# Perceiver layer on one core: plain fp32 experts, gating inside the attention's output part, half-depth low query scores

**Profile.** The page is one execution under the profiler, slowest core; times in us unless marked ns, Lnnn a source line. Parts: engine busy times, 40 slices in busy tenths (PEclk is TensorE's granted clock), DMA queues, the critical chain, the costliest instruction groups (busy, mean ns, idle before and its releaser), DMA issues. The chain is left out here.

```text
span 3384.1 us, 64012 instructions
## 1 busy us (share of the span) xinstructions
PE 3105.9 (92%) x25686; PEld 2778.4 (82%) x25686; DVE 1996.9 (59%) x3501; ACT 1595.0 (47%) x3187; POOL 191.3 (6%) x102
## 2 busy tenths in 40 slices
PE   6899999999999999999999999999689599868886
PEld 5799888889888988888998898888447499758886
DVE  5355655555565555556556555555334888657774
ACT  3355555555555555555555555555312600045553
POOL 0000000000000000000000000000040500122222
PEclk9899999999999999999999999999789555768898
DMA  7311211121121122112112112110440000066663
GB/s 298 120 38 50 73 56 43 60 62 50 44 72 56 37 72 62 44 51 77 38 50 72 56 43 66 44 50 25 99 99 1 17 0 0 18 217 203 205 214 107
DMA packets 233738, 252.98 MB, mean 75 GB/s; under 512 B 21256, under 2 KB 168872, under 8 KB 233024
## 3 DMA queue, kind: packets, MB, share of 16 engines
q1 hardware_dynamic: 231968, 241.79, 23.0%
q0 software_dynamic: 1280, 4.20, 0.4%
q10 hardware_dynamic: 288, 4.19, 0.3%
HBM read 215.42 MB, written 34.70 MB: 74 GB/s over the span
## 5 line engine op out<-in xcount | busy, mean ns | idle before, releaser
L209 PE MATMUL fills<-wv_group,ctxT_hi 128*128 128x256 f32 x4096 | 794.6, 287 | 1.3 <-DVE ctxT_lo L411 0.6
L217 PE MATMUL fills<-ctxT_hi,wk_pairs 128*128 128x512 f32 x2048 | 695.1, 401 | 0.7 <-DVE keys L426 0.6
L209 PEld LDWEIGHTS fills<-wv_group,ctxT_hi 128*128 128x128 f32 x4096 | 655.8, 192 | 8.4 <-issue 3.1
L426 DVE SCALAR_TENSOR_TENSOR keys<-fills,bk,keys 64x512 fp32r<-64x512 f32 x512 | 383.5, 749 | 411.5 <-ACT keys L343 407.8
L209 PE MATMUL fills<-wv_group,ctxT_lo 128*128 128x256 f32 x2048 | 579.7, 283 | 0.0
L343 ACT ACTIVATE keys<-fills,bk 64x512 fp32r<-64x512 f32 x512 | 350.5, 685 | 415.0 <-PE fills L217 411.8
L217 PEld LDWEIGHTS fills<-ctxT_hi,wk_pairs 128*128 128x128 f32 x2048 | 387.2, 189 | 80.3 <-DVE ctxT_lo L411 1.7
L419 DVE TENSOR_TENSOR values<-fills,values 128x512 fp32r<-128x512 f32 x256 | 176.8, 691 | 426.9 <-ACT values L338 426.9
L217 PE MATMUL fills<-ctxT_lo,wk_pairs 128*128 128x512 f32 x1024 | 402.0, 393 | 0.0
L209 PEld LDWEIGHTS fills<-wv_group,ctxT_lo 128*128 128x128 f32 x2048 | 392.9, 192 | 1.9
L463 DVE TENSOR_TENSOR probsT<-probsT_ps,probsT 128x512 fp32r<-128x512 f32 x504 | 348.2, 691 | 67.5 <-ACT probsT L375 58.3
(11 more groups left out here) (231 smaller groups left out, 3824.3 us busy)
## 6 DMA issues: line engine op xcount, KB each, us to landing
e_raw<-in_L_ffn_W SPq DMA_DIRECT2D x64, 1024.0 KB, 5.4
ctx_stage<-in_ctx SPq DMA_DIRECT2D x128, 256.0 KB, 3.0
wv_group<-wv_split SPq DMA_DIRECT2D x64, 512.0 KB
wk_pairs<-wk_split SPq DMA_DIRECT2D x128, 256.0 KB, 3.2
q<-q_split SPq DMA_DIRECT2D x256, 64.0 KB, 2.7
q_split<-p_qb SPq DMA_DIRECT2D x16, 512.0 KB, 3.7
o_parts<-o_half SPq DMA_DIRECT2D x128, 64.0 KB, 1.6
a_ua<-o_parts SPq DMA_DIRECT2D x32, 256.0 KB, 7.6
```

The costliest lines, as they stand in the source:

```text
L209: last = nc.tensor.matmul(pJ[:, bank[0], 256 * k:256 * k + 256], c[:, t, s:s + P], wv[:, w, t, :], start=t + n == 0, stop=t == DT - 1 and ...
L217: last = nc.tensor.matmul(pJ[:, bank[0], :], wk[:, p, w, t, :], c[:, t, 512 * j:512 * j + 512], start=t + n == 0, stop=t == DT - 1 and n == 2)
L426: last = nc.vector.scalar_tensor_tensor(out=keys[DK:P, x, 512 * j:512 * j + 512], in0=pJ[DK * a:DK * a + DK, bk_, :], scalar=bk_sb[:, 4 * ...
```

**Timings so far.**

- median of 3 runs: 3381.97 us (3379.68 to 3383.21)
- the profiled execution: 3385.79 us, span 3384.1 us
- busy: PE 3105.9 (92%), PE weight loads 2778.4 (82%), DVE 1996.9 (59%), ACT 1595.0 (47%), POOL 191.3 (6%)
- mean granted clock of PE: 0.919 of full speed
- moved by DMA: 252.98 MB

**Computes.**

```python
scores = einsum('bshk,bthk->bhts', k, q / 8)          # cross attention
out    = einsum('bhts,bshk->bthk', softmax(scores), v) @ Wo + bo
...
for _ in range(20):                                    # self attention, log_alpha
    la = la - logsumexp(la, axis=-1); la = la - logsumexp(la, axis=-2)
...
top1 = argmax(softmax(xf @ wg)); slot = top1 * 161 + rank   # experts
buf  = zeros((8 * 161 + 1, 512)).at[slot].set(xf)
h    = gelu(eb @ W1 + b1); y = h @ W2 + b2             # W1 512x2048, W2 2048x512
out  = gathered * combine_w
```

**Change tried.**

1. Scores: the four matmuls with the hi query stay as they are. The four with the lo query have 64 rows only, the hi keys; lo query by lo keys is dropped. The keys' hi part stands in partitions 0 to 63 for even chunks and 64 to 127 for odd ones, the lo part in the other half, so the low matmuls use alternate halves of the array. `bk_sb` has 128 partitions and two DMAs.
2. Zero rows: memset (now on POOL) and the 11 DMAs stand in the Sinkhorn block.
3. Gating stands in the output part: in the loop over b normalise(b - 3) on DVE, sqrt (`deviation`) and copy on ACT, on PE gate(b - 4) ahead of project(b - 1) and x_turn(b - 3) behind it, with one PSUM bank `pX` for all turned tiles; the rest, the slot chain and the scatter follow behind project(7). Semaphore clearing and the meeting of all engines come after the scatter.
4. The first expert's weights (8 MB) are loaded by SP from the start of the output part, into buffers that hold whole experts, two of them. Expert e + 2's chunks are loaded as e's are used. The loop over the experts is written out.
5. Experts in plain fp32: one matmul of 161 columns per (f, k) in place of two; no splits, no sums. Gelu reads PSUM. `ph` and `py` have three banks each, the turns have their own two. `rows_turn` of the next expert stands behind the first down tile, `results_turn` behind the next expert's second up tile.

```diff
-        bk_sb = sb("bk", [DK, XH], F32)
+        bk_sb = sb("bk", [P, XH], F32)
...
+        def hi_rows(j):
+            return slice(DK * (j % 2), DK * (j % 2) + DK)
+
+        def lo_rows(j):
+            return hi_rows(j + 1)
...
-                    for n in range(2):
-                        last = nc.tensor.matmul(pS[:, 512 * c:512 * c + 512], q[:, i, n, :],
-                                                keys[:, i, 512 * c:512 * c + 512], start=n == 0, stop=n == 1)
+                    nc.tensor.matmul(pS[:, 512 * c:512 * c + 512], q[:, i, 0, :],
+                                     keys[:, i, 512 * c:512 * c + 512], start=True, stop=False)
+                for c in range(NCH):
+                    r = hi_rows(c)
+                    last = nc.tensor.matmul(pS[:, 512 * c:512 * c + 512], q[r, i, 1, :],
+                                            keys[r, i, 512 * c:512 * c + 512], start=False, stop=True)
...
-                    last = nc.scalar.activation(keys[0:DK, x, 512 * j:512 * j + 512], pJ[DK * a:DK * a + DK, bk_, :],
-                                                ACT.Identity, bias=bk_sb[:, 4 * g + x:4 * g + x + 1])
+                    last = nc.scalar.activation(keys[hi_rows(j), x, 512 * j:512 * j + 512], pJ[DK * a:DK * a + DK, bk_, :],
+                                                ACT.Identity, bias=bk_sb[hi_rows(j), 4 * g + x:4 * g + x + 1])
...
-                        out=keys[DK:P, x, 512 * j:512 * j + 512], in0=pJ[DK * a:DK * a + DK, bk_, :],
-                        scalar=bk_sb[:, 4 * g + x:4 * g + x + 1],
-                        in1=keys[0:DK, x, 512 * j:512 * j + 512].bitcast(F32), op0=ALU.add, op1=ALU.subtract)
+                        out=keys[lo_rows(j), x, 512 * j:512 * j + 512], in0=pJ[DK * a:DK * a + DK, bk_, :],
+                        scalar=bk_sb[hi_rows(j), 4 * g + x:4 * g + x + 1],
+                        in1=keys[hi_rows(j), x, 512 * j:512 * j + 512].bitcast(F32), op0=ALU.add, op1=ALU.subtract)
...
+                def normalise(b):
+                    dve.wait_ge(std_ready, b + 1)
+                    step(nc.vector.reciprocal(rstd[:, b:b + 1], std[:, b:b + 1]))
+                    nc.vector.tensor_scalar(xn[:, b, :], x1[:, b, :], mv[:, b, 0:1], rstd[:, b:b + 1],
+                                            ALU.subtract, ALU.mult).then_inc(normed, 1)
...
+                    if b >= 3:
+                        normalise(b - 3)
                     if b >= 2:
                         add(b - 2)
...
+                    if b >= 4:
+                        gate(b - 4)
                     if b:
                         project(b - 1)
+                    if b >= 3:
+                        x_turn(b - 3)
                 project(B - 1)
+                gate(B - 4)
+                x_turn(B - 3)
+                gate(B - 3)
+                pe.wait_ge(turned_out, B - 2)
+                nc.tensor.transpose(pX[:, 0, :], b1r[:, :], ident[:, :])
+                nc.tensor.transpose(pX[:, 1, 0:E * DT], b2r[:, :], ident[0:E * DT, 0:E * DT]).then_inc(b_turned, 1)
+                pe.wait_ge(b_out, 2)
+                x_turn(B - 2)
+                gate(B - 2)
+                x_turn(B - 1)
+                gate(B - 1)
+                pe.wait_ge(hot, 1)
+                pe.wait_ge(consts, 2)
+                flat = oh[:, :, :].rearrange("p b e -> p (b e)")
+                nc.tensor.matmul(pr.rearrange("p b e -> p (b e)"), before[:, :], flat, start=True, stop=True)
+                nc.tensor.matmul(pc.rearrange("p b e -> p (b e)"), ones[:, :], flat,
...
+                    if b >= 2:
+                        deviation(b - 2)
+                    if b >= 4:
+                        turn_out(b - 4)
...
+                def up_tile(e, f):
+                    n = NF * e + f
+                    if f == 0:
+                        pe.wait_ge(x_ready, e + 1)
+                    if f % 4 == 0:
+                        pe.wait_ge(w1_in[e % 2][f // 4], 16 * (e // 2) + 16)
+                    if n >= UB:
+                        pe.wait_ge(gelus, n - UB + 1)
+                    for k in range(DT):
+                        last = nc.tensor.matmul(ph[:, n % UB, 0:CAP], w1s[e % 2][:, k, P * f:P * f + P], xe[:, k, :],
+                                                start=k == 0, stop=k == DT - 1)
...
+                def down_tile(e, d):
+                    n = DT * e + d
+                    if n >= DB:
+                        pe.wait_ge(y_sum, n - DB + 1)
+                    for f in range(NF):
+                        if d == 0:
+                            if f % 4 == 0:
+                                pe.wait_ge(w2_in[e % 2][f // 4], 16 * (e // 2) + 16)
+                            pe.wait_ge(gelus, NF * e + f + 1)
+                        last = nc.tensor.matmul(py[:, n % DB, 0:CAP], w2s[e % 2][:, f, P * d:P * d + P], h[:, f, :],
+                                                start=f == 0, stop=f == NF - 1)
+                        if d == DT - 1 and f % 4 == 3 and f < NF - 1:
+                            last.then_inc(w2_used, 1)
+                    last.then_inc(down, 1)
...
+                rows_turn(0)
+                for e in range(E):
+                    for f in range(NF):
+                        up_tile(e, f)
+                        if f == 1 and e:
                             results_turn(e - 1)
...
+                for e in range(E):
+                    for f in range(NF):
+                        n = NF * e + f
+                        act.wait_ge(up, n + 1)
+                        nc.scalar.activation(h[:, f, :], ph[:, n % UB, 0:CAP], ACT.Gelu, bias=route.b1T[:, n:n + 1]).then_inc(gelus, 1)
+                        if f == 1 and e:
                             results_out(e - 1)
...
+                    if e:
+                        results_out(e - 1)
+                    for d in range(DT):
+                        n = DT * e + d
+                        dve.wait_ge(down, n + 1)
+                        nc.vector.tensor_scalar(yT[:, d, :], py[:, n % DB, 0:CAP], route.b2T[:, n:n + 1], None, ALU.add).then_inc(y_sum, 1)
+                        if d == 0 and e + 1 < E:
+                            rows(e + 1)```

PE's order in the cross attention around one head's scores (`scores`, from `keys` and `q`), before:

```order
L209 MATMUL fills<-wv_group,ctxT_hi 128x256
L269 MATMUL o_ps<-probsT,values 128x256 x4
L256 MATMUL probsT_ps<-ident,probs 128x128 x4
L245 MATMUL scores<-keys,q 128x512 x8
L209 MATMUL fills<-wv_group,ctxT_hi 128x256
```

More of the change, by code:

```diff
@@ L1223, in _ @@
                             products(g, a_p, r_p, c_sums)
+                @block.sync
+                def _(sp):
+                    sp.wait_ge(zeroed, 1)
+                    rows = E * CAP
+                    for r in range(0, rows, P):
+                        n = min(P, rows - r)
+                        sp.dma_start(buf[r:r + n, :], zero[0:n, :]).then_inc(zero_out, 16)
+                    sp.wait_ge(zero_out, 16 * -(-rows // P))
                 @block.scalar
@@ L1231, in _ @@
                 def _(pool):
+                    nc.gpsimd.memset(zero[:, :], 0.0).then_inc(zeroed, 1)
                     pool.wait_ge(wo_hi, 1)
@@ L1266, in _ @@
                             invert(it, NG + g, g, c_sums, c32, c_p, c_ready)
+        for n in first_weights:
+            weights.make(n)
         with ExitStack() as s6:
@@ new lines, in project @@
+                def project(b):
+                    pe.wait_ge(o_lo, b + 1)
+                    if b >= 2:
+                        pe.wait_ge(added, b - 1)
+                    for c in range(DT):
+                        for k, (m, w) in enumerate(((0, 0), (0, 1), (1, 0))):
+                            last = nc.tensor.matmul(pY[:, b % 2, :], oT[:, b % 2, m, c, :], wo_p[:, w, c, :],
+                                                    start=c + k == 0, stop=c == DT - 1 and k == 2)
+                    last.then_inc(projected, 1)
@@ L1587, in gate, with x_turn @@
+                def x_turn(t):
+                    pe.wait_ge(normed, t + 1)
+                    if t:
+                        pe.wait_ge(turned_out, t)
+                    for c in range(DT):
+                        last = nc.tensor.transpose(pX[:, c, :], xn[:, t, P * c:P * c + P], ident[:, :])
+                    last.then_inc(x_turned, 1)
                 def gate(t):
@@ new lines, in experts @@
+def experts(nc, x2, route, weights, ident, buf, ybuf, out, used):
+    es = ExitStack()
+    with es:
+        sb = lambda n, s, d, e=es: e.enter_context(nc.sbuf_tensor(n, s, d))
+        ps = lambda n, s, d, e=es: e.enter_context(nc.psum_tensor(n, s, d))
+        sem = lambda n: new_semaphore(nc, n, used)
+        w1s, w2s, w1_in, w2_in = weights.w1s, weights.w2s, weights.w1_in, weights.w2_in
+        w1_load, w2_load = weights.load1, weights.load2
+        backs = [sem(f"h_back{t}") for t in range(B)]
@@ L1694, in _ @@
+                    for c in range(FC):
+                        if e + 2 < E:
```

(12 more changed lines are left out.)

625 lines of the change are left out of this document (218 added, 407 removed).

**Effect.** Run time went down by 1.8%.

The changed kernel takes 3319.9 us (median of 4 runs, 3314.95 to 3323.82) where the kernel before takes 3380.8 on the same chip: a ratio of 0.9822, 95% interval 0.9811 to 0.9834, 61 us. The profiled execution spans 3322.1 us, against 3384.1.

The account below looks back on a forecast made before the run. PE was taken as the bound, nearly full in cross attention, with gating a chain between engines. Terms +5 +0.7 +0 +1.7 -0.7 -48.9 -1.0 = -43.2 took 3385.8 to 3342.6, less 3.8: 3339 us, range 3310 to 3390.

Parts of the forecast that it names:

- Experts, -48.9 forecast: Expert stage: eight experts in plain fp32 take 303.9 us against 352.80, ends -52 and -38.
- most of the gain is the 44.3 us of waits: Experts: PE's eight waits for DVE sums at the down part, 44.3 us, make up most of the -48.9.
- The rival that loads are not hidden: Experts: fp32 weight loads add to the matmuls, 63.5 us per expert, +225, giving 3565; chance 0.01.
- the forecast's own range: Whole kernel, cases where neighbouring low matmuls overlap: 3317 to 3366 us; chance 0.64.
- Low scores, +5 forecast: Cross attention scores: half-depth low matmuls overlap in pairs but pay for switching, 1.01 against 0.97 us per head, +5.
- the second half starts a load behind the first: Low scores: the pair's second matmul starts 0.11 us late, so the low part takes 0.60 plus 0.41 us.
- halves one after the other: Low scores: the two array halves do not overlap, +52 instead of +5, 3386; chance 0.20.
- a price at every change of half: Low scores: each change between array halves costs 0.20 us, +129, giving 3463; chance 0.07.
- Output part and gating, 0 forecast: Output part and gating: loop grows by 12.2 us, tail takes 14.2, so the scatter starts where it did before: 0.
- a rival of 18 us: Output part's loop over b: PE's clock may fall to half, costing about 18 us more, 3357; chance 0.08.
- Edges, +1.0 forecast: Between scatter and experts: clearing semaphores and meeting +1.7 us, ACT's cast of the rows gone -0.7.
- Nothing for the rest: Zero rows in the Sinkhorn block and first weights loaded early: no cost counted; expert rows behind weights have thinnest cover.

Follow-up runs that it names:

- experiment 2: Changed kernel with hi keys of all chunks in partitions 0 to 63, so all four low matmuls use the same half: 3377.6 us, 0.9996.
- Experiments 4 and 6: Changed kernel with gate(b - 4) behind project(b - 1): 3305.5 us; changed kernel with all turns and gates behind the loop: 3311.7 us.
- experiment 5: Changed kernel with the first expert's weights loaded only in the expert block, none in the output part: 3324.0 us, 0.9844.
- experiment 3: Changed kernel with a head's low matmuls in chunk order 0, 2, 1, 3, so halves come low, low, high, high: 3319.3 us, 0.9821.

**Why the prediction was right, and where it was off.**

**Experts, -48.9 forecast, -49.5 measured.** Each number held: two records per product, 0.137 us apart (0.138), the start at 0.50 of the clock for 6.0 us (6), no wait at the down part, 37.85 us from one expert to the next (38). What did not hold is the remark that most of the gain is the 44.3 us of waits: the clock gave 21.7 more, and the dearer products took 16.6 back. The sum did not need that remark, since it was built from what the new stage takes. The rival that loads are not hidden is out: 303 us, not 529. Two range ends were added up wrongly, without effect here: 0.145 with the 3 us gives -34.5, not -38, and the lower end of the forecast's own range comes to 3313, not 3317.

**Low scores, +5 forecast, -4 measured.** The mechanism was right: neighbours overlap and a price is paid (the timeline after, and experiment 2); the size was off by enough to turn the sign. The step that failed is that the second half starts a load behind the first. The loads of both halves run at once, so the low part is 0.67 us plus some 0.2 around it, 0.87 and not 1.01. The Trainium skill, "TensorEngine Tiling (Array Packing)", Key Properties, says that different tiles load weights and multiply in parallel, and the trace agrees: the starts of a pair lie 0.01 us apart or less. A second slip made the old cost too high: 0.97 is four times the mean pitch of all eight matmuls, which holds a first one of 0.32, while the last four took 0.92. The 0.05 us that are left per head show between the first score and the second matmul behind the scores (2.11 to 2.06 on average), 6.5 us for 128 heads. Of these about 4 are left between the first and the last score of the stage; where the rest goes is not shown. The rivals, halves one after the other and a price at every change of half, are out: they would have made the low part 1.38 and 1.98 us.

**Output part and gating, 0 forecast, +2.8 measured.** Right in sum, by two errors. The loop grew by 18.2 us (49.6 to 67.8), not 12.2: the four waits (5.5 forecast as 6) and the gates and turns came as worked out, but the clock that PE lost behind the waits, which I had as a rival of 18 us, came with a third of that, 5.6 us in three projections. The tail took 11.0 us, not 14.2, since PE still had the full clock up to 2960.4, for the first 3.7 us of it. Experiments 4 and 6 show that the place of the gate was a loss of 14 us against a better one, and of 8 against no place in the loop at all (13.3 and 9.4 in the profiles' loop and tail).

**Edges, +1.0 forecast, -1.8 measured.** The scatter and the way to the experts took 24.1 us to the first turn (25.1 before), in spite of clearing and meeting there; the way from the first turn to the first up matmul fell from 4.3 to 3.6. I did not test which part of it the barrier is.

**Nothing for the rest.** The zero rows and the first weights cost nothing visible; experiment 5 puts what the early load gives at about 4 us. The rows behind 8 MB on SP's queue were not late: PE waits once in the experts.

**What I had not in the sum, -8.3.** The cross attention's output projection. The working went by what the diff moves in time, not in memory; the address of the tiles in a stage whose DMA engines are busy for 0.76 of its time was a term too. In the kernel before it is worth 5.6 us; in the changed kernel, put back by 96 bytes, 1.4 us that do not stand out from the noise. That the time came this low inside the range is in this part luck: nothing in the prediction looked at it.

**What to carry to other kernels.**

Where a stall sits on the bound engine, ask for two costs: the wait itself, and the clock that may be lost behind it (5.5 and 5.6 us in the loop here, 44.4 and 21.7 in the experts). Then put the waiting step behind work that is ready (one moved call, 14 us). Half-depth matmuls pay only in pairs on different rows, and here only little (about 4 us for 512 matmuls), because going in and out costs nearly as much as the overlap gives. When a change moves allocations, look at the stages that wait for DMA, and at the addresses of their tiles, even where no line of them is touched.

**What the runs showed of the hardware that I had not expected.**

- Matmuls of 64 rows in different halves start within 0.01 us of each other, with their loads, and, by the starts of experiment 3, a half that is free takes a later matmul past one that waits for the other half: the order low, low, high, high costs nothing (0.66 against 0.67 us).
- With four waits of 1.25 to 1.75 us a loop of 68 us had a granted clock of 0.77; with the gate moved and the waits gone it took 55 us at 0.85.
- Loads to addresses 96 past a multiple of 256 bytes landed later than at multiples: 10.1 to 10.2 against 8.9 to 9.3 us for one of 2 MB, 7.0 to 7.6 against 6.3 to 6.6 for those of 256 KB in pieces of 512 bytes.
